# Two layernorm seams of a two-layer transformer in blocks of 128 tokens, group tables built by compare and turn, one select matmul for scales

### Which function is being tuned?

```python
x = resid                                                     # (1, 1024, 512), float32
x = x + layernorm(attn0(layernorm(x), Wq, Wk, Wv, Wo))        # layer 0, 32 heads of 16
x = x + layernorm(ffn0(layernorm(x), qweights, zeros, scales, g_idx))
x = x + layernorm(attn1(layernorm(x), ...))                   # layer 1
x = x + layernorm(ffn1(layernorm(x), ...))

def ffn0(x):                                                  # 4-bit weights, HIDDEN 512, INTER 1376
    W = lambda qw, qz, sc, g: sc[g] * (nibbles(qw) - (nibbles(qz)[g] + 1.0))
    gate, up = split(x @ W(gate_up))                          # 4 groups
    return (silu(gate) * up) @ W(down)                        # 10 groups
```

### Which lines change?

Three things are done together. (1) Class `Seam` does both seams in blocks of 128 tokens: ACT makes both scales, POOL the residual add, DVE the statistics and the low part, with a step loop in which block s is in its first norm, s-1 in its second and s-2 in its copies. s1 is joined with the turns and Wo products of the attention in the new stage `finish_layer0`; s2 is put at the end of stage f0. (2) `finish_layer0` also makes f0's tables: the indices are spread with one per partition by a turn, compared with the group numbers in `hots`, and the one-hot tiles turned back on PE. The first tile's nibbles are loaded and unpacked there. (3) High and low parts of the scales lie in one table (partitions 0 and 32), so that one matmul over 42 partitions takes the place of two over 4 or 10. `statistics` is `bn_stats` then `bn_aggr`; `inverse` is `reciprocal` then the shift.

```diff
+class Seam:
+    def gpsimd(self, pool, b):
+        r = b % self.RING
+        pool.wait_ge(self.x_loaded[r], 16 * (b // self.RING + 1))
+        pool.wait_ge(self.normed, b + 1)
+        pool.tensor_tensor(self.x_new[:, r, :], self.x_new[:, r, :], self.x_in[:, r, :], ALU.add).then_inc(self.x_ready, 1)
...
+    def scalar(self, act, s):
+        if s < TB:
+            self.root(act, 0, s)
+        if not last and 0 <= s - 1 < TB:
+            self.root(act, 1, s - 1)
+        if s < TB:
...
+            act.wait_ge(self.shifted[0], s + 1)
...
+            act.activation(self.x_new[:, s % self.RING, :], self.out(s), ACT.Identity, scale=self.rstd[0][:, s:s + 1],
+                           bias=self.shift[0][:, s:s + 1]).then_inc(self.normed, 1)
...
+        b = s - 1
+        if 0 <= b < TB:
+            act.wait_ge(self.shifted[1], b + 1)
+            if b >= 2:
+                act.wait_ge(self.turned, b - 1)
+            act.activation(self.xn[:, b % 2, :], self.x_new[:, b % self.RING, :], ACT.Identity, scale=self.rstd[1][:, b:b + 1],
+                           bias=self.shift[1][:, b:b + 1]).then_inc(self.xn_ready, 1)
+        b = s - 2
+        if 0 <= b < TB:
+            act.wait_ge(self.turned, b + 1)
+            act.activation(self.turned_to[0][:, :, b * P:(b + 1) * P], self.turn_banks[b % 2][:, :].rearrange("p (k t) -> p k t", k=KT),
+                           ACT.Copy).then_inc(self.hi, 1)
...
+    def vector(self, dve, s):
+        if s < TB:
+            self.ready(dve, s)
+            self.statistics(dve, 0, s, self.out(s))
+        if not last and 0 <= s - 1 < TB:
+            dve.wait_ge(self.x_ready, s)
+            self.statistics(dve, 1, s - 1, self.x_new[:, (s - 1) % self.RING, :])
+        if s < TB:
+            self.inverse(dve, 0, s)
+        if 0 <= s - 1 < TB:
+            self.inverse(dve, 1, s - 1)
+        b = s - 2
+        if 0 <= b < TB:
+            dve.wait_ge(self.hi, b + 1)
+            cols = slice(b * P, (b + 1) * P)
+            dve.tensor_tensor(self.turned_to[1][:, :, cols], self.turn_banks[b % 2][:, :].rearrange("p (k t) -> p k t", k=KT),
+                              self.turned_to[0][:, :, cols].bitcast(F32), ALU.subtract).then_inc(self.lo, 1)
...
+def finish_layer0(core, consts, xh, xl, ctxn, wo_h, wo_l, x_src, x_dst, tables, io):
...
# POOL
+                pool.wait_ge(scale_hi, 2)
+                pool.wait_ge(scale_lo, 1)
+                pool.tensor_tensor(sel_gu[32:32 + GU_GROUPS, :, :].rearrange("g s n -> g (s n)"), scale_gu,
+                                   sel_gu[0:GU_GROUPS, :, :].bitcast(F32).rearrange("g s n -> g (s n)"), ALU.subtract).then_inc(scale_lo, 1)
+                pool.wait_ge(scale_lo, 2)
+                for b in range(TB):
+                    way.gpsimd(pool, b)
...
# DVE
+                for n in range(KT):
+                    low(n)
+                dve.wait_ge(zq_loaded, 32)
+                zero_bits(zq_gu[64:64 + GU_GROUPS, :], bits_gu, 0, NIBBLES)
+                for n in range(KT, 2 * KT):
+                    low(n)
+                zero_bits(zq_dn[96:96 + GROUPS, :], bits_dn, 0, NIBBLES)
...
+                dve.tensor_scalar(sel_gu[64:64 + GU_GROUPS, :, :].rearrange("g s n -> g (s n)"), bits_gu, 1.0, None, ALU.add).then_inc(zeros_set, 1)
...
+                step(lambda c, g: dve.tensor_copy(idf[c, :], ids[c, :]))
+                step(lambda c, g: dve.tensor_scalar(wrap[c, :], idf[c, :], 0.0, g, ALU.is_lt, ALU.mult))
+                step(lambda c, g: dve.tensor_tensor(idf[c, :], idf[c, :], wrap[c, :], ALU.add))
+                step(lambda c, g: dve.tensor_scalar(wrap[c, :], idf[c, :], 0.0, g - 1, ALU.max, ALU.min))
...
+                for r in (0, 32, 64):
+                    dve.tensor_tensor(hots[:, :, r:r + GROUPS], id_of[:, :].unsqueeze(2).to_broadcast([P, TILES, GROUPS]),
+                                      group[:, :].unsqueeze(1).to_broadcast([P, TILES, GROUPS]), ALU.is_equal).then_inc(hots_set, 1)
+                for s in range(TB + 2):
+                    way.vector(dve, s)
...
# PE
+                project(0)
+                project(1)
+                pe.wait_ge(at_lo, 8)
+                pe.wait_ge(id_step, 8)
+                pe.transpose(at_banks[0][:, 0:HALF // 8], wrap[:, :], ident[0:HALF // 8, 0:HALF // 8]).then_inc(ids_turned, 1)
+                project(2)
+                for b in range(TB):
...
+                    way.tensor(pe, b)
+                    if b + 3 < TB:
+                        project(b + 3)
...
 def swiglu(...):                      (DVE, end of the stage)
-                for b in range(4, 8):
-                    add(FT - 1, b)
+                for s in range(TB + 2):
+                    if TB // 2 <= s < TB:
+                        add(FT - 1, s)
+                    way.vector(dve, s)
...
# PE, select
-                            pe.matmul(zo, hot, zero_gu[:, :, cols], start=True, stop=True)
-                            pe.matmul(so, hot, sch_gu[:, :, cols], start=True, stop=False)
-                            mm = pe.matmul(so, hot, scl_gu[:, :, cols], start=False, stop=True)
+                            pe.matmul(zo, zero_gu[0:64 + GD, (2 * c + i) * P:(2 * c + i + 1) * P], sel_gu[0:64 + GD, :, cols], start=True, stop=True)
+                            mm = pe.matmul(so, hot[0:32 + GD, :], sel_gu[0:32 + GD, :, cols], start=True, stop=True)
```

More of the change, by code:

```diff
@@ L240, in _, with __init__, tiles, load @@
                     t.then_inc(turned, 1)
+class Seam:
+    RING = 4
+    def __init__(self, core, name, consts, x_src, x_dst, out, ready, tiles, turned_to=None, turn_banks=None):
+        self.ident, _, self.eps, _ = consts
+        self.src = x_src.rearrange("(b p) d -> b p d", p=P)
+        self.dst = x_dst.rearrange("(b p) d -> b p d", p=P)
+        self.out, self.ready, self.turn_banks, self.turned_to = out, ready, turn_banks, turned_to
+        self.x_in, self.x_new, self.xn, self.small = tiles
+        small = lambda n, i: self.small[:, n * TB * 6 + i * TB:n * TB * 6 + (i + 1) * TB]
+        self.stats = [self.small[:, 2 * TB * 6 + i * TB * 6:2 * TB * 6 + (i + 1) * TB * 6].rearrange("p (b s) -> p b s", s=6) for i in range(2)]
+        self.mv = [self.small[:, i * TB * 6:i * TB * 6 + 2 * TB].rearrange("p (b s) -> p b s", s=2) for i in range(2)]
+        self.std = [small(i, 2) for i in range(2)]
+        self.rstd = [small(i, 3) for i in range(2)]
+        self.shift = [small(i, 4) for i in range(2)]
+        sem = lambda n: core.sem(f"{name}_{n}")
+        self.x_loaded = [sem(f"x_loaded{i}") for i in range(self.RING)]
+        self.stored = [sem(f"stored{i}") for i in range(self.RING)]
+        self.summed = [sem(f"summed{i}") for i in range(2)]
+        self.spread = [sem(f"spread{i}") for i in range(2)]
+        self.rooted = [sem(f"rooted{i}") for i in range(2)]
+        self.inverted = [sem(f"inverted{i}") for i in range(2)]
+        self.shifted = [sem(f"shifted{i}") for i in range(2)]
+        self.normed, self.x_ready, self.xn_ready = sem("normed"), sem("x_ready"), sem("xn_ready")
+        self.turned, self.hi, self.lo = sem("turned"), sem("hi"), sem("lo")
+    SMALL = 4 * TB * 6
+    @staticmethod
+    def tiles(sb):
+        return (sb("x_in", [P, Seam.RING, D])[:, :, :], sb("x_new", [P, Seam.RING, D])[:, :, :],
+                sb("xn", [P, 2, D])[:, :, :], sb("small", [P, Seam.SMALL])[:, :])
+    def load(self, sp, b):
+        if b >= self.RING:
+            sp.wait_ge(self.x_ready, b - self.RING + 1)
+        sp.dma_start(self.x_in[:, b % self.RING, :], self.src[b]).then_inc(self.x_loaded[b % self.RING], 16)
+    def sync(self, sp):
+        for b in range(TB):
+            if b + self.RING < TB:
+                self.load(sp, b + self.RING)
+            sp.wait_ge(self.x_ready, b + 1)
+            sp.dma_start(self.dst[b], self.x_new[:, b % self.RING, :]).then_inc(self.stored[b % self.RING], 16)
+        for i in range(self.RING):
+            sp.wait_ge(self.stored[i], 16 * (TB // self.RING))
+    def gpsimd(self, pool, b):
[3 more added lines that the diff above has]
+        pool.tensor_tensor(self.x_new[:, r, :], self.x_new[:, r, :], self.x_in[:, r, :], ALU.add).then_inc(self.x_ready, 1)
+    def root(self, act, i, b):
+        act.wait_ge(self.spread[i], b + 1)
+        act.activation(self.std[i][:, b:b + 1], self.mv[i][:, b, 1:2], ACT.Sqrt, bias=self.eps[:, 0:1]).then_inc(self.rooted[i], 1)
+    def scalar(self, act, s):
+        last = self.turned_to is None
+        if s < TB:
[3 more added lines that the diff above has]
+        if s < TB:
+            if s >= self.RING:
+                act.wait_ge(self.stored[s % self.RING], 16 * (s // self.RING))
+            act.wait_ge(self.shifted[0], s + 1)
+            if not last and s >= self.RING:
+                act.wait_ge(self.xn_ready, s - self.RING + 1)
+            act.activation(self.x_new[:, s % self.RING, :], self.out(s), ACT.Identity, scale=self.rstd[0][:, s:s + 1],
```

(122 more changed lines are left out.)

194 lines of the change are left out of this document (148 added, 46 removed).

### What does the profiler show before the change?

One profiled execution on the slowest core, in us unless ns is written; L12 is line 12 of the kernel. 1 busy time (PEld: TensorE's weight loads), 2 busy tenths in 40 slices (PEclk: granted clock), 3 DMA queues, 4 the chain that ended last, 5 costly groups with the idle time before them and its releaser, 6 DMA issues. The chain is left out here.

```text
span 1936.7 us, 28058 instructions
## 1 busy us (share of the span) xinstructions
PE 1698.7 (88%) x8961; PEld 1327.8 (69%) x8961; DVE 1063.3 (55%) x2265; ACT 790.7 (41%) x1735; POOL 636.2 (33%) x617
## 2 busy tenths in 40 slices
PE   4979999954999938999999999999999999999675
PEld 3845565543777726877787877878778778778553
DVE  3477777246555563645545545545455455455644
ACT  3137777631222223534443444444344335344331
POOL 3023222123333232532532543533334425233311
PEclk9979999976999968999999999999999999999878
DMA  3621211022111031000000010000000000000212
GB/s 110 147 45 41 37 18 19 2 90 66 35 47 28 0 109 38 23 6 28 22 6 27 22 32 2 27 27 6 22 27 22 5 27 22 16 0 12 74 47 87
DMA packets 69415, 68.91 MB, mean 36 GB/s; under 512 B 10039, under 2 KB 46523, under 8 KB 69308
## 3 DMA queue, kind: packets, MB, share of 16 engines
q1 hardware_dynamic: 69322, 67.87, 12.8%
HBM read 53.80 MB, written 13.63 MB: 35 GB/s over the span
## 5 line engine op out<-in xcount | busy, mean ns | idle before, releaser
L1073 POOL TENSOR_TENSOR a_probs<-a_probs,a_rinv 128x128 f32<-128x128 f32 (+7 forms) x256 | 285.6, 1147 | 636.1 <-DVE a_rinv L1264 636.1
L1282 DVE TENSOR_TENSOR a_pt_l<-bank,a_pt_h 128x256 fp32r<-128x256 f32 (+1 forms) x448 | 222.7, 499 | 412.4 <-ACT a_pt_h L1185 391.5
L1185 ACT ACTIVATE a_pt_h<-bank 128x256 fp32r<-128x256 f32 (+1 forms) x448 | 199.0, 444 | 570.6 <-PE bank L1423 569.7
L1227 DVE CUSTOM_DVE_ANT_0 a_probs<-slot,mask 128x1024 f32<-128x1024 f32 (+7 forms) x256 | 193.0, 754 | 67.4 <-PE slot L246 59.5
L709 DVE CUSTOM_DVE_ANT_0 a_junk<-slot,mask 128x128 f32<-128x128 f32 (+7 forms) x256 | 181.1, 752 | 58.8 <-PE slot L736 57.3
L1423 PE MATMUL bank<-ident,a_probs 128*128 128x128 f32 x1152 | 202.4, 276 | 11.3 <-POOL a_probs L1073 5.7
L1147 ACT ACTIVATE a_probs<-a_probs,a_low 128x1024 f32<-128x1024 f32 (+7 forms) x256 | 197.6, 775 | 25.7 <-DVE a_low L1227 24.7
L246 PE MATMUL bank<-a_pt_h,a_vh 128*128 128x256 f32 (+1 forms) x448 | 178.9, 399 | 15.6 <-DVE a_vl L1220 15.6
L684 ACT ACTIVATE a_pt<-bank 128x512 f32<-128x512 f32 (+3 forms) x384 | 161.4, 499 | 56.6 <-PE bank L763 54.0
L1423 PEld LDWEIGHTS bank<-ident,a_probs 128*128 128x128 f32 x1152 | 143.1, 141 | 43.5 <-DVE a_pt_l L1282 10.4
L246 PE MATMUL slot<-a_kh,a_qh 128*128 128x512 f32 (+3 forms) x384 | 139.1, 362 | 37.3 <-DVE a_ql L1220 14.1
(11 more groups left out here) (252 smaller groups left out, 3686.5 us busy)
## 6 DMA issues: line engine op xcount, KB each, us to landing
wq_raw<-in_L_attn_w_q SPq DMA_DIRECT2D x32, 256.0 KB
a_wo_raw<-in_L_attn_w_o SPq DMA_DIRECT2D x32, 256.0 KB
x_after<-acc SPq DMA_DIRECT2D x6, 1024.0 KB
s_x_in<-x_after SPq DMA_DIRECT2D x6, 1024.0 KB, 5.6
f_raw<-in_L_ffn_qweight_gu SPq DMA_DIRECT2D x80, 64.0 KB, 2.2
a_q_stack<-q_parts SPq DMA_DIRECT2D x30, 128.0 KB
f_raw<-in_L_ffn_qweight_down SPq DMA_DIRECT2D x10, 256.0 KB, 3.3
q_first<-q_parts SPq DMA_DIRECT2D x18, 128.0 KB, 4.6
```

What stands on the lines that cost most here:

```text
L1073: pool.tensor_tensor(block_of(u, b), block_of(u, b), rinv[:, u % NB, b:b + 1].to_broadcast([P, width(u, b)]), ALU.mult).then_inc(norm_done, 1)
L1185: act.activation(pt_h[:, n % 4, c:HALF], tbank[n % 2][:, c:HALF], ACT.Copy).then_inc(pt_hi, 1)
L1227: dve.tensor_tensor_reduce(block_of(u, b), slot_of(n)[:, 0:w], mask[:, T - w:T], 1.0, 3e38, ALU.add, ALU.min, low[:, i, b:b + 1]).then_inc ...
L1282: dve.tensor_tensor(pt_l[:, n % 4, c:HALF], tbank[n % 2][:, c:HALF], pt_h[:, n % 4, c:HALF].bitcast(F32), ALU.subtract).then_inc(pt_lo, 1)
```

### What were the times without the change?

| what | value |
|---|---|
| median of three runs | 1936.86 us |
| the profiled execution | 1938.44 us, its span 1936.7 us |
| PE / DVE / ACT / POOL busy, share of the span | 88% / 55% / 41% / 33% |
| 404.5 to 461.5 us (s1 and f0's tables): PE / DVE busy, granted clock | 9.55 / 48.47 of 57.0 us, 0.54 |
| 461.5 to 688 us (the tiles of f0): PE / DVE busy, granted clock | 222.00 / 118.03 of 226.5 us, 0.97 |
| 688 to 724 us (s2): PE / DVE busy, granted clock | 8.23 / 27.70 of 36.0 us, 0.61 |
| last turn of the context begins / Wo products end | 376.93 to 381.45 / 403.85 us |

### Faster or slower?

Run time stayed within half a per cent, up by 0.39%.

The changed kernel takes 1945.69 us, the median of eight runs (1942.58 to 1947.92), against 1937.56 us for eight runs of the kernel before: a ratio of 1.0039, with a 95% interval of 1.0029 to 1.005. It is slower by about 8 us. The profiled execution spans 1944.6 us against 1936.7 us.

A forecast was written before the change was run, and what follows sets the result against it. In both seams PE was to wait for DVE, ACT and POOL, and to be the bound in the tiles between; 14 - 11 + 7 = 10 us gained gave 1926 us, with 1912 to 1940 holding it 8 times in 10.

The forecast's parts named there:

- First seam and tables: Seam before f0's first weights: Wo's products hide, long casts go; 41 us seam, weights at about 446, 14 us gained.
- The step of 5.0 us: First seam, eight steps: each closes a loop through in-order DVE and ACT, about 5.0 us, with POOL's 1.3 us add hidden.
- The preparation: Before the first seam's steps: low parts, bits, scales and indices keep DVE and POOL until about 398.
- Second seam: Seam after the tiles: starts about 685.4, same 5.0 us loop, some 45 us to 731 against 29.5 before; 11 us lost.
- Select: The 11 tiles on PE: each loses four matmuls of 256 columns and one of 512, 0.7 us; about 7 us gained.
- The way named as the strongest to a slower kernel: First seam: PE stays at the low clock, turns and projection take about 7 us a block; 16 us more, 1942 us.

### Why was the prediction wrong?

The measured outcome is +8 us, and its main cause is not in the stages that the change rewrites. It is the place of layer 1's attention loop in DVE's code. The change puts 39 more DVE instructions ahead of that loop; these alone, put as idle increments into the kernel before, made it take 1946.6 us against 1938.0, and the changed kernel with its loop moved on by another 15 took 1927.5 us against 1945.7. The prediction summed the stages of the diff and took every other stage as fixed; that is the step that fails first, worth 9.8 us of the two traces (964.31 against 954.50 us from the first turn to the last of the eight).

How the place costs: DVE's instructions come in transfers of 8 KB, 128 instructions apart, and a turn of the loop has 306. Over four such pieces the loop is fetched again in each turn, with a wait of 2.7 us behind the jump back; when its head lies only three instructions ahead of a piece's end, as the change put it, a second wait of 1.6 to 1.8 us follows. With its head 12 instructions into a piece the loop lies in three, is not fetched again, and takes 947.4 us with the change and 947.5 without it. The prediction named nothing of the kind, in its sum or among the ways to a slower kernel.

The forecast of 1926 us was 19.7 us too low: 11 of them are in the select, 9.8 in the loop's place and 1.7 in the first seam, and the second seam gives 2.5 back; what is left is rounding and the start of the traces.

The Trainium skill, "Runtime: NRT & Kernel Launch", section "Instruction fetch mechanics", says that a taken branch whose target is not in the resident window makes the engine fetch the target before it can go on. The changed kernel's trace agrees (2.8 us between the jump at 1064.66 and the next instruction at 1067.49, with a transfer at 1065.69). The page's blocks of 16 KB do not fit DVE here: its transfers are of 8192 bytes and lie 128 instructions apart.

The terms of the sum, one by one:

- First seam and tables, 14 us to be gained, the first weights at 446: they came at 445.89, 14.4 us earlier, but 2.05 us of this belong to a trace that starts earlier, so 12.3 us were gained. The step of 5.0 us measured 4.6 (416.23 to 420.86), because the single instructions overlap a little (the two statistics start 0.82 us apart, ACT's two scales and its copy 0.7 us). The preparation ended at 399.7, not 398. Right in mechanism and within 2 us in size.
- Second seam, 11 us to be lost: 8.5 us were. The forecast mechanism, a loop through DVE and ACT in which each ends a step by waiting for the other, is shown: with DVE's low part made one step later the second seam shortened from 50.9 to 42.5 us, and the kernel, with its loop moved on by 15 instructions in both, from 1927.5 to 1914.1. The change thus trades halves of four blocks, with long strings of work on each engine, for steps that wait twice.
- Select, 7 us to be gained on the bounding engine (0.7 us in each of 11 tiles is 7.7, entered as 7): the tiles took 4.0 us more. This is the other step that failed, by 11 us. The prediction took the distance of 0.12 us between matmuls from rows in which neighbours have the same 4 partitions, and kept it for matmuls that alternate between 74 and 42. These stood 0.21 to 0.32 us apart, so that four cost more than the six did: 1.39 us a chunk against 1.22 (507.72 to 508.94 before). With all of them over 128 partitions, as the products beside them, they stood 0.12 apart and the kernel took 1910.6 us in place of 1927.5, both with the loop moved on by 15 instructions (this kernel's scales come out wrong, and only its time is read). The cost could have been read before the change: there the first select over 4 partitions came 0.32 us behind a product over 128, where two products stood 0.23 apart, and took 0.38 us in place of 0.28. The Trainium skill, "TensorEngine Tiling (Array Packing)", section "Tiling Modes", says that a change of tiling mode drains the engine, and its modes are of 128, 64 and 32 rows. It does not say there which mode a plain matmul is in; if each takes the smallest that holds its partitions, 74 goes with 128, and 42 and 10 are two others. The traces agree with that reading as far as they go: from 128 to 74 partitions nothing was lost (0.24 us), and between 74 and 42, 10 and 42, and 42 and 128 each change was. No run has the selects at other counts within one such mode.
- The way named as the strongest to a slower kernel, PE at the low clock through the first seam at 16 us more, did not come. Its first projection there ran at 0.43 us a matmul (402.3 to 406.7), the next ones at 0.23, and the granted clock over the seam was 0.79, shown in the row of the stretch (columns: us; busy time and instructions of PE, weight loads, DVE, ACT, POOL; clock; DMA):

```profile
399.70:441.30 41.60, 26.61 (x119) 20.41 (x119) 23.51 (x74) 22.97 (x45) 10.20 (x8) 0.79 0.23 76
```

So of the 10 us forecast as gain, the stages gave none (-12.3 + 4.0 + 8.5 = +0.2), and the code's place took 9.8 more. With the loop at the same place, 12 instructions into a piece, the kernel took 0.9943 of the time before with the change and 0.9963 without it, with intervals that overlap (0.9927 to 0.996 and 0.9951 to 0.9976): by itself the change is not shown to be worth anything.

### What carries over to other kernels?

When a program has a loop that is long in one engine's instructions, every edit ahead of it moves its head against the pieces in which code is fetched: read that engine's waits at the jump back for which the profile shows no releaser ("issue"), and count instructions, before a few microseconds are put down to the edit. A comparison of two kernels is fair only with the loop at the same place, which some idle increments in a stretch of waiting give. Merging small matmuls can cost more than it saves if the ones that are left differ in partition count from their neighbours; a select over all 128 partitions was cheaper here than one over 42. A kernel with right values needs zeros in the added rows, and no run here has that. And in a pipeline of in-order engines, look for the pair that wait for each other within one step, and put the last operation one step later.

### What did the runs show of the hardware?

- DVE's code comes in transfers of 8192 bytes, 128 instructions apart. A loop of 306 instructions in three of these pieces ran its turns with no transfer and no wait (31 and 29 transfers on that queue in the whole execution, 947.4 and 947.5 us for the stretch); the same loop over four pieces cost 954.5 us with one wait of 2.7 us behind each of six jumps back (head 42 instructions ahead of a piece's end, 59 transfers), and 964.3 to 964.6 us with a second wait of 1.6 to 1.8 us (head 3 ahead of it, 61 and 59 transfers).
- Matmuls of 256 columns start 0.12 us apart where partition counts are equal (4 and 4, or 128 and 128) and 0.21 to 0.32 us apart where they alternate between 74 and 42. A matmul over 74 partitions behind one over 128 lost nothing (0.24 us behind a product of 512 columns, where two such products stand 0.23 apart).
- A DVE instruction over 10x512 elements took 6.08 us (389.94 to 396.02) while POOL worked on 4x2752 elements from 388.68 to 395.74; one over 4x2752 elements that began at 388.32, ahead of POOL's, took 1.58 us. The kernel before has the like: its cast over 10x1376 elements took 6.63 us from 439.52, beside POOL's work on 4x2752 elements from 439.27 to 445.41. No run here isolates it.
